# The pass that finds the maxima of the attention scores runs between the expert tiles

## What was changed

The first pass of the attention (the maxima) moves into the expert block. A fixed plan puts its 180 entries (11 units of each of the 16 groups, and one transpose of the maxima for each batch) into 112 of the 127 tile steps, from step 4 on, in the order of batches 1, 2, 3, 0. The mask is no longer a matmul: VectorE reads the scores in PSUM and a mask in SBUF with tensor_tensor_reduce, one instruction for each head and row tile, which adds, takes the maximum, and writes a bf16 tile that nothing reads. The expert block keeps two PSUM banks for gate and up alone, one for each of its other products, and three go to the scores; its loops are written out. All four batches of q and k are loaded in the expert block, and batches 1 to 3 once more in the attention block. The maxima go to DRAM once for a batch. The attention block keeps the second pass with five PSUM banks instead of two, masks two blocks of a bank by one matmul where there are two, and has its other steps set closer together.

```diff
     shared.qk_parts = dram("qk_parts_dram", [3, 2 * KD, P, T], BF16)
     shared.v_dram = dram("v_dram", [T, D])
-    shared.max_dram = dram("max_dram", [NG, 3, G, SEQ], BF16)
+    shared.max_dram = dram("max_dram", [BATCH, 3, HEADS, SEQ], BF16)
...
+PASS_ORDER = [b % BATCH for b in range(1, BATCH + 1)]
+MUNITS = [(3, [h]) for h in range(G)] + [(2, [h]) for h in range(G)] + [(1, [0, 1]), (1, [2, 3]), (0, [0, 1, 2, 3])]
+
+
+def maxima_plan(tiles):
+
+    entries = []
+    for k, b in enumerate(PASS_ORDER):
+        for r in range(GPB):
+            entries += [("max", k, b, r, c, heads) for c, heads in MUNITS]
+        entries.append(("turn", k, b, None, None, None))
+    first, rate = 4, (8, 5)
+    plan = [[] for _ in range(tiles)]
+    for n, entry in enumerate(entries):
+        plan[first + n * rate[1] // rate[0]].append((n, entry))
+    return entries, plan
+
...
-    bank = shared.bank
-    psX, psGU, psH, psY = bank[0:2], bank[2:4], bank[4:6], bank[6:8]
+    bank, q_rows, k_rows, max_dram = shared.bank, shared.q_first, shared.k_first, shared.max_dram
+    psX, psGU, psH, psY, bS = bank[0], bank[1:3], bank[3], bank[4], bank[5:8]
...
-        token = sb("token", [P, 2], U32)
-        token_ready, waited = sem("token_ready"), sem("ewaited")
+        mx = sb("mx", [P, 2, HEADS, TPB])
+        junk = sb("junk", [P, 3, SEQ], BF16)
+        negm = sb("negm", [HEADS * TPB, 3, P], BF16)
...
+            def maxima_out(kk):
+                sp.wait_ge(m_part3, kk + 1)
+                sp.dma_start(max_dram[PASS_ORDER[kk]].rearrange("a h (c t) -> (h c) a t", t=P), negm[:]).then_inc(m_out, 16)
+                if kk == BATCH - 1:
+                    sp.wait_ge(m_out, 16 * BATCH)
+                    sp.dma_start(q_rows[ROWS:ROWS + 3], max_dram[PASS_ORDER[kk]]).then_inc(shared.max_in, 16)
+
...
+            for m in range(PER_HALF):
+                load(m)
+            sp.wait_ge(ones_made, 1)
+            sp.dma_start(k_rows[ROWS:ROWS + 3].rearrange("a h (c t) -> a (h c) t", t=P), repeat(ones[:].unsqueeze(1), 1, HEADS * TPB)).then_inc(shared.ones_in, 16)
+            loaded, turned, done = PER_HALF, 0, 0
+            for s in range(N + 3):
+                if s >= 3:
+                    store(s - 3, (s - 3) % 2)
+                if turned < BATCH and done > last_turn[turned]:
+                    maxima_out(turned)
+                    turned += 1
+                if loaded < len(loads) and (loaded < 2 * PER_HALF or done >= half_read(loads[loaded][0])):
+                    load(loaded)
+                    load(loaded + 1)
+                    loaded += 2
+                done += len(plan[s]) if s < N else 0
+            assert loaded == len(loads) and turned == BATCH
             sp.wait_ge(y_stored[0], 16 * ((N + 1) // 2))
             sp.wait_ge(y_stored[1], 16 * (N // 2))
...
         def _(pool):
-            def load(j, b, use):
-
-                wait(pool, x_in[b], 16 * use)
-                pool.sem_inc(waited, 1)
-                pool.tensor_copy(token[:, b:b + 1], slot_token[:, bass.ds(j, 1)]).then_inc(token_ready, 1)
-                pool.wait_ge(token_ready, j + 1)
-                pool.sem_inc(waited, 1)
+            def gather(j):
                 wait(pool, xt_done, j - 1)
-                pool.sem_inc(waited, 1)
-                pool.indirect_dma_start(out=xg[:, b, :], out_offset=None, in_=shared.xn_dram,
-                                        in_offset=bass.IndirectOffsetOnAxis(ap=token[:, b:b + 1], axis=0)).then_inc(x_in[b], 16)
-
-            for j in range(3):
...
+            def scores(n, entry):
+
+                kind, kk, b, r, c, heads = entry
+                wait(pe, s_read, n - 2)
+                bk = bS[n % 3]
+                if kind == "turn":
+                    pe.wait_ge(s_read, n)
+                    pe.transpose(bk[0:HEADS * TPB, 0:P], mx[:, kk % 2].rearrange("p h c -> p (h c)"), ident).then_inc(s_done, 1)
+                    return
+                if r % (GPB // KD) == 0 and (c, heads) == MUNITS[0]:
+                    pe.wait_ge(half_in[r * KD // GPB], 16 * 2 * len(QPART) * (kk + 1))
+                w = P * (c + 1)
+                for i, hd in enumerate(heads):
+                    hh = G * r + hd
+                    mm = pe.matmul(bk[:, i * w:(i + 1) * w], q_rows[0:ROWS, hh, c * P:(c + 1) * P], k_rows[0:ROWS, hh, 0:w],
+                                   start=True, stop=True)
+                mm.then_inc(s_done, 1)
...
+            for s in range(N + 3):
+                extra = plan[s] if s < N else []
+                if s >= 3:
+                    turn_h(s - 3)
+                if s < N:
+                    turn_x(s)
+                for n, entry in extra[0:1]:
+                    scores(n, entry)
+                if 1 <= s <= N:
+                    gate_up(s - 1, expert(s - 1))
+                if s < N:
+                    pe.reg_load(number[s % REGS], tile_expert[0:1, s:s + 1])
+                for n, entry in extra[1:]:
+                    scores(n, entry)
+                if s >= 3:
+                    down(s - 3, expert(s - 3))
...
+            def part1(n, kk):
+                act.wait_ge(s_done, n + 1)
+                wait(act, m_out, 16 * kk)
+                nc.scalar.activation(negm[:, 0, :], bS[n % 3][0:HEADS * TPB, 0:P], ACT.Copy, scale=-1.0).then_inc(m_part1, 1)
+
...
+            def maxima(n, entry):
+                kind, kk, b, r, c, heads = entry
+                bk = bS[n % 3]
+                if kind == "turn":
+                    dve.wait_ge(m_part1, kk + 1)
+                    dve.scalar_tensor_tensor(out=mrest[:], in0=bk[0:HEADS * TPB, 0:P], scalar=-1.0, in1=negm[:, 0, :],
+                                             op0=ALU.mult, op1=ALU.subtract).then_inc(s_read, 1)
+                    dve.wait_ge(s_read, n + 1)
+                    dve.tensor_copy(negm[:, 1, :], mrest[:]).then_inc(m_part2, 1)
+                    dve.wait_ge(m_part2, kk + 1)
+                    dve.tensor_tensor(negm[:, 2, :], mrest[:], negm[:, 1, :], ALU.subtract).then_inc(m_part3, 1)
+                    return
+                dve.wait_ge(s_done, n + 1)
+                w = P * (c + 1)
+                for i, hd in enumerate(heads):
+                    ins = dve.tensor_tensor_reduce(junk[:, n % 3, i * w:(i + 1) * w], bk[:, i * w:(i + 1) * w], mask[:, SEQ - w:SEQ], 1.0, NEG,
+                                                   ALU.add, ALU.max, mx[:, kk % 2, G * r + hd, c:c + 1])
+                ins.then_inc(s_read, 1)
+
+            dve.memset(ones[:], 1.0).then_inc(ones_made, 1)
+            dve.memset(mask[:, 0:SEQ - P], 0.0).then_inc(mask_made, 1)
+            dve.tensor_copy(mask[:, SEQ - P:SEQ], constant(shared, "future")).then_inc(mask_made, 1)
+            dve.wait_ge(mask_made, 2)
+            for s in range(N + 3):
+                extra = plan[s] if s < N else []
+                if s < N:
+                    copy_xT(s)
+                for n, entry in extra[0:1]:
+                    maxima(n, entry)
+                if 1 <= s <= N:
+                    gated(s - 1)
+                if s >= 3:
+                    copy_y(s - 3)
+                for n, entry in extra[1:]:
+                    maxima(n, entry)
 
 
 def attention_block(nc, shared):
 
...
-            sp.dma_start(ks[1][ROWS:ROWS + 3], ks[0][ROWS:ROWS + 3]).then_inc(ones_in, 16)
-            for g in range(LEAD):
-                max_rows(g)
...
+            sp.dma_start(ks[1][ROWS:ROWS + 3], ks[0][ROWS:ROWS + 3]).then_inc(ones_copied, 16)
+            load_qk(1, 0)
+            load_qk(1, 1)
             sp.dma_start(w_o[:], A["woT"].rearrange("(p k) n -> p k n", k=KD)).then_inc(wo_in, 16)
...
-                if k % GPB == 1 and k > GPB and (k + 3) // GPB < BATCH:
-                    load_qk((k + 3) // GPB, 1)
+            for t in range(2, NT):
...
+            def values(t):
+                s, r, b = t // GPB, t % GPB, t % 2
+                if r == 0:
+                    pool.wait_ge(v_in[s], 16)
+                wait(pool, pv_done, t - 1)
+                pool.tensor_copy(vpad[:, b, :, :, 0:HD],
+                                 vraw[:, s, :, G * HD * r:G * HD * (r + 1)].rearrange("p j (h d) -> p j h d", d=HD)).then_inc(vpad_ready, 1)
+
+            def gather(t):
+                b = t % 2
                 wait(pool, combined, t - 1)
-                pool.sem_inc(cwaited, 1)
-                pool.tensor_copy(idx[:, b, :], slot[:, bass.ds(t, 1), :].rearrange("p a j -> p (a j)")).then_inc(cidx_ready, 1)
+                pool.tensor_copy(idx[:, b, :], slot[:, t, :]).then_inc(cidx_ready, 1)
                 pool.wait_ge(cidx_ready, t + 1)
-                pool.sem_inc(cwaited, 1)
                 for j in range(TOPK):
                     pool.indirect_dma_start(out=gath[:, b, j, :], out_offset=None, in_=shared.slots_y,
                                             in_offset=bass.IndirectOffsetOnAxis(ap=idx[:, b, j:j + 1], axis=0)).then_inc(gathered[b], 16)
...
+
```

(125 more changed lines are left out.)

220 lines of the change are left out of this document (63 added, 157 removed).

## The computation

```python
# x: (4, 512, 256)
xn = _layernorm(x)
# attention: 16 heads of 16
q, k = _apply_rope(q), _apply_rope(k)
scores = jnp.einsum('bhqd,bhkd->bhqk', q, k) / np.sqrt(HEAD_DIM)
causal = jnp.tril(jnp.ones((S, S), dtype=bool))
scores = jnp.where(causal, scores, -jnp.inf)
attn = jax.nn.softmax(scores, axis=-1)
out = jnp.einsum('bhqk,bhkd->bhqd', attn, v)
attention = out.transpose(0, 2, 1, 3).reshape(B, S, 256) @ Wo.T
# experts: 32, each token goes to 6 of them
g = jnp.einsum('th,ehm->etm', xf, gate_w)
u = jnp.einsum('th,ehm->etm', xf, up_w)
eo = jnp.einsum('etm,emh->eth', jax.nn.silu(g) * u, down_w)
routed = jnp.einsum('te,eth->th', combine, eo)
shared = jax.nn.silu(xf @ sh_gate_w) * (xf @ sh_up_w) @ sh_down_w
result = x + attention + (routed + shared)
```

## Where the time went without the edit

| | |
|---|---|
| median of 3 runs | 760.62 us (760.45 to 765.01) |
| the profiled execution's own time | 762.75 us |
| its span | 760.9 us |
| PE busy over the span | 675.3 us (89%) |
| DVE busy | 446.7 us (59%) |
| POOL busy | 359.8 us (47%) |
| ACT busy | 282.8 us (37%) |

### One profiled run, no edit

How to read it: one execution, slowest core, us unless ns; L and a number is a source line. 1 busy time by engine, 2 the same in 40 slices (tenths; PEclk the granted TensorE clock), 3 DMA queues, 4 the chain that set the end, 5 groups by cost and what they waited for, 6 DMA issues and landing times. The chain is left out here.

```text
span 760.9 us, 15197 instructions
## 1 busy us (share of the span) xinstructions
PE 675.3 (89%) x3844; PEld 459.8 (60%) x3846; DVE 446.7 (59%) x1028; ACT 282.8 (37%) x611; POOL 359.8 (47%) x545
## 2 busy tenths in 40 slices
PE   4999788881999999999999999996769799889986
PEld 4744465551777777777777777773435365455543
DVE  6599687771344444444444444445858778778641
ACT  2332465654222222222222222220236455445660
POOL 1033699995444444444444444424235463454620
PEclk9999899995899999999999999996779999999997
DMA  7575488984355433333333332433995897793320
GB/s 235 165 144 107 145 232 263 263 252 130 118 158 156 132 107 102 104 103 103 103 104 104 103 107 96 95 89 110 123 141 123 146 163 142 144 189 88 101 63 28
DMA packets 87972, 102.37 MB, mean 135 GB/s; under 512 B 10895, under 2 KB 77423, under 8 KB 87935
## 3 DMA queue, kind: packets, MB, share of 16 engines
q1 hardware_dynamic: 75058, 70.60, 36.9%
q0 software_dynamic: 10704, 29.24, 15.8%
q10 hardware_dynamic: 2176, 2.10, 0.9%
HBM read 70.33 MB, written 31.52 MB: 134 GB/s over the span
## 5 line engine op out<-in xcount | busy, mean ns | idle before, releaser
L852 POOL DMA_INDIRECT xg<-xn_dram,token x127 | 123.9, 976 | 161.9 <-PE bank L867 159.1
L874 PE MATMUL bank<-w_gu,exT 128*128 x508 | 174.6, 467 | 0.0
L890 PE MATMUL bank<-w_dn,ehT 88*128 x508 | 130.8, 379 | 1.1 <-ACT ehT L923 1.1
L948 DVE TENSOR_TENSOR eh<-bank,esilu 128x176 f32<-128x176 f32 x127 | 43.4, 342 | 142.7 <-ACT esilu L928 142.7
L1308 DVE TENSOR_REDUCE mx<-bank 128x1 f32<-128x512 f32 (+3 forms) x176 | 107.9, 633 | 20.6 <-PE bank L1137 19.9
L890 PEld LDWEIGHTS bank<-w_dn,ehT 88*128 88x128 f32 x508 | 96.2, 190 | 35.0 <-issue 1.5
L1108 POOL DMA_INDIRECT gath<-slots_y_dram,cidx x96 | 92.3, 962 | 37.4 <-issue 24.4
L874 PEld LDWEIGHTS bank<-w_gu,exT 128*128 128x128 f32 x508 | 88.9, 195 | 27.5 <-issue 1.0
L1255 ACT ACTIVATE pt<-bank 128x512 f32<-128x512 f32 x128 | 75.8, 597 | 65.5 <-PE bank L1158 55.5
L928 ACT ACTIVATE esilu<-bank 128x176 f32<-128x176 f32 x127 | 40.3, 318 | 134.9 <-PE bank L874 134.9
L923 ACT ACTIVATE ehT<-bank 88x256 f32<-88x256 f32 x127 | 48.3, 380 | 102.3 <-PE bank L883 102.3
(11 more groups left out here) (148 smaller groups left out, 967.1 us busy)
## 6 DMA issues: line engine op xcount, KB each, us to landing
slots_y_dram<-ey SPq DMA_DIRECT2D x127, 128.0 KB, 1.7
qk_parts_dram<-front SPq DMA_DIRECT2D x24, 256.0 KB, 2.7
front<-qk_parts_dram SPq DMA_DIRECT2D x48, 128.0 KB, 3.4
w_dn<-in_down_w_dram SPq DMA_DIRECT2D x4, 1408.0 KB
w_gu<-in_gate_w_dram SPq DMA_DIRECT2D x16, 352.0 KB, 4.0
w_gu<-in_up_w_dram SPq DMA_DIRECT2D x16, 352.0 KB, 4.4
q_second<-qk_parts_dram SPq DMA_DIRECT2D x24, 128.0 KB, 7.4
k_second<-qk_parts_dram SPq DMA_DIRECT2D x24, 128.0 KB, 8.4
```

The lines of the kernel that those rows point to most:

```text
L852: pool.indirect_dma_start(out=xg[:, b, :], out_offset=None, in_=shared.xn_dram, in_offset=bass.IndirectOffsetOnAxis(ap=token[:, b:b + 1], ...
L874: mm = pe.matmul(psGU[b][:, 0:2 * M].rearrange("p (g m) -> p g m", g=2), xT[:, b, k, :], w_gu[:, :, bass.ds(e, 1), k, :].rearrange("p g e ...
L890: mm = pe.matmul(psY[b][:, 0:D], hT[:, b, k, :], w_dn[:, bass.ds(e, 1), k, :].rearrange("p e n -> p (e n)"), start=(k == 0), stop=(k == 1))
```

## A guess before measuring

TensorE was taken to bound the expert block and GpSimd the shortened attention block. From 760.6 us, plus 60 in the expert block and minus 77 in the attention block, gave about 743 us, range 715 to 774.

## Timing with the edit

Change in run time: +5.0%.

The changed kernel took 799.95 us (median of 4 runs, 799.52 to 802.07) against 761.02 us for the kernel before: a ratio of 1.0505, 95% interval 1.0465 to 1.0546. The prediction was 743 us, at most 774.

The account below looks back on a forecast made before the run.

Parts of the forecast that it names:

- +60 us in the expert block: Expert block: moved score matmuls, single PSUM banks and transpose stalls lengthen it by 60 us, from 308 to 368.
- -77 us in the attention block: Attention block: without the maxima pass it shrinks from 247 us to 170 us, a gain of 77.
- The step on the moved matmuls: Expert block, TensorE: 34 us of columns plus half of 28 us of weight loads, 48 us, 2.9 us for each of 112 steps.
- The further 12 us in the expert block: Expert block: waits from one bank instead of two for three products and a stall at each of four transposes.
- The step on the fused instruction: Expert block, VectorE: 256 fused instructions take about 125 us; about 2.2 us of work a step, under TensorE's 2.9.
- The way to 780 us: Expert block: fused instructions take about 190 us, VectorE sets 3.3 us steps, block grows 97 us; slower by over 1%: 0.19.
- the 170 us for the attention block: Attention block: GpSimd limits at 140 us for 16 groups, plus 4 us opening, about 20 us tail and some contention.
- 6 us for contention: Attention block: allowance of 6 us for second q and k loads contending with the gathers.
- this opening and this coupling: Attention block: dropping three group openings with DRAM round trips and the coupling of both passes counted towards the 77 us gain.

## Review

### Why the prediction was wrong: the block that lost work did not get as short as its engines allowed

The prediction was 743 us, from +60 us in the expert block and -77 us in the attention block. The kernel took 799.95 us. The expert block came out as forecast (+61.4 us up to its last down product, the last step of its last tile), the attention block gave back 24.6 us. The whole miss is there.

**The main cause of the slower kernel.** The score matmuls were moved from a block that could not get much shorter into a block where TensorE has hardly any idle time (2.7 of 320.5 us). There the 127 tiles take 368.9 us instead of 320.4, +48.5 us, and the start of the block came 12.9 us later; the attention block took 219.8 us instead of 244.4. That makes +36.8 us of span. With reductions over 128 columns only, VectorE had 50 us less to do and the tiles still took 367.0 us, so the +48.5 us are not VectorE's. 40 of them are more busy time of TensorE (317.8 to 358.0 us), 8 are idle time (2.7 to 11.0 us), most of it at transposes that wait for gathered tokens (1.6 to 8.2 us).

**The step on the moved matmuls was right in kind, its exact figure partly luck.** The estimate was 34 us of columns and half of 28 us of weight loads, 48 us; the tiles took 48.5 us more, but TensorE's busy time grew by 40, and waits for tokens that the estimate did not have made up the rest. It also took a tile at 2.43 us, 308 us over all 127; from first to last down product a tile takes 2.52 us (320.4 over 127). The sum does not use that figure.

**The further 12 us in the expert block were right in size and wrong in kind.** They were forecast as stalls from single PSUM banks and the four transposes of the maxima. They were the opening: 18 loads of 128 KB issued around the first token gathers, at a DMA share of 0.9 between 160 and 206 us. With these loads put behind the stores, and the maxima begun six tiles later, the first down product came at 194.2 us instead of 209.0, and the kernel took 785.3 us.

**The step on the fused instruction was a little low and did not matter.** It was put at 125 us of VectorE time. It took 117.4 us for the 256 operations and 21.3 us for 256 reads of the accumulator, 138.7 us. The Trainium skill (VectorE: DVE Perf Modes, "Two Vector instructions with no wait between them") has it that an operation which also writes out its accumulator is two instructions; the trace agrees, with 83 ns for each second one. The way to 780 us that the prediction named, VectorE setting a step of 3.3 us, did not happen; 799.95 us came by another way, which it did not name.

**The step that failed is the 170 us for the attention block.** It was a sum of GpSimd's own pace: 4 us of opening, 140 us for 16 groups of gathers, 20 us of tail and 6 us for contention. Measured, in the same terms: 8.6 us of opening, 188.4 us from the first gather's start to the last one's end, 22.8 us of tail, together 219.8 us. Opening and tail missed by 7 us, the stretch of the gathers by 42. GpSimd was busy 103 us in the block, about as the prediction had it; beyond its pauses between gathers it stood waiting, 31 us for TensorE, 20 for VectorE's additions and 11 for v rows. Of the 48 us above the 140 that the gathers were given, 10 to 14 are their pace: they stretched over 150 us where the additions waited for nothing, and over 154 us where the q and k loads were missing. The other 34 to 38 us come from late rows and what waits behind them, to which the prediction gave the 6 us for contention.

**What held it is a ring of in-order queues, and late DMA pushes it.** VectorE makes six additions for each token tile, in order ahead of the next normalisation; they wait for gathered rows and for base rows. TensorE's transposes wait for the normalisation, ScalarE and GpSimd wait for TensorE, and new gathers and base loads are issued only when additions two tiles back are done. In the first 77 us of the block the DMA engines were busy all the time, most of it with q and k of the next batches; base loads took 17 and 19 us to land, and VectorE waited 124 us for rows in all. Each side of this was taken away alone:

| changed kernel, attention block | block | opening, gathers, tail | kernel |
|---|---|---|---|
| as it is | 220 us | 8.6, 188.4, 22.8 | 799.95 us |
| no q and k loads | 185 us | 8.4, 153.8, 22.5 | 768.4 us |
| all loads, additions wait for no rows | 170 us | 8.0, 150.2, 11.7 | 750.1 us |
| additions one group later, all else whole | 195 us | 9.1, 164.7, 21.0 | 776.7 us |

The long stretch of the gathers needs both, the loads and the waits in VectorE's order: with either of them gone it falls from 188 us to 150 to 154. (In the third row new gathers and base loads do not wait for the additions either.) With all traffic and no waits of the additions the block takes 170 us, at a DMA share of 0.87. So neither TensorE, ScalarE, GpSimd nor the DMA engines needed more than that; the coupling did. That this is just the predicted 170 us is in part chance: the gathers took longer than forecast and the tail shorter, as the last normalisation no longer stood behind the last additions. With the 22.5 us of tail that remained where only the loads were missing, the same block would take about 181 us, an estimate from these rows. The error was to price each engine by its rate and the DMA by 6 us, and not to ask what each in-order queue has in front of the operation that others wait for.

**Why before did not suffer as much.** There the same q and k loads cost 24 us (738.3 us without them), against 32 us in the changed kernel. The likely reason, argued and not tested, is that the opening of the maxima pass and groups of about 10 us of TensorE work hid part of the DMA time, which came to light when that work moved away. The prediction counted this opening and this coupling as pure gain. But this is only 8 us. With the loads left out of both kernels the changed one is still 30 us slower (768.4 against 738.3): its attention block then takes 185 us against 220, which gives back 35 us, and its expert block, opening included, costs about 61.

**What stays open.** In the run whose additions waited for nothing, gathers and base loads also no longer waited for additions. Of the 50 us that it gave, the order of VectorE alone is shown to be worth 25. Of the other 25, some 10 are the shorter tail of that run, and some 15 may be more of the same or the two-tile buffers. The clock has a share in the block too, which no run separates: for the same matmuls TensorE was busy 148.6 us at a mean granted clock of 0.79 in the changed kernel, and 138.8 us at 0.89 where the additions waited for nothing. The two gains with the whole computation, about 23 us for later additions and 15 us for later first loads, were not run together; their sum would bring the kernel to about 762 us, level with before, by estimate only.

The Trainium skill (DMA: Bandwidth & Descriptors, "Issuing engines are not separate DMA queues") says that transfers started by the sync engine, ScalarE or GpSimd all end up on the same 16 DMA engines and interleave. The trace agrees: the first gathers, issued by GpSimd from 586.5 us on, served an addition only at 606.35 us while the sync engine's 24 loads kept the DMA share at 0.96.

### What to carry to other kernels

Work moved out of a stage is worth its own time only if that stage has nothing else behind it: look what it hid (here DMA traffic and handoffs) and read the waits of the stage as it will be without it. Work moved into a stage whose engine is busy without a gap lengthens the stage by nearly all of its time, here by 48.5 us for 34 us of columns and their weight loads. When no engine of a stage is busy throughout, look at in-order queues: an operation that others wait for should not stand behind one that waits for a transfer; one group more between a gather and its use gave 25 us here for a shift of one index.

### What the runs showed of the hardware

The q and k loads cost more DMA time than their bytes suggest. In the DMA view of the changed kernel's attention block (queue, packets, MB, share of 16 engines):

```profile
q1 hardware_dynamic: 15178, 14.28, 39.8%
q0 software_dynamic: 4608, 12.59, 25.4%
```

and of the block without the loads:

```profile
q0 software_dynamic: 4608, 12.59, 24.4%
q1 hardware_dynamic: 4854, 4.77, 8.3%
```

Of 220 and 185 us these are 87.6 and 15.4 us on the sync queue, so 72 us of all 16 engines for 9.5 MB, 132 GB/s; the gathers moved 12.6 MB in 45 to 56 us, 225 to 280 GB/s. The packets differ: 0.92 KB in the mean for the q and k loads (9.51 MB in 10,324), 2.7 KB for the gathers (12.59 MB in 4,608). The loads of q and k also write 16 partitions each, the gathers 128; which of their differences costs the time was not tried.

The fused mask-and-max took 680, 547, 417 and 285 ns for 512, 384, 256 and 128 columns, and 83 ns more for each read of the accumulator. A plain reduce of 512 columns had taken 683 ns. Fusing the mask cost VectorE only the accumulator reads and the loss of instructions over several heads, and took the mask's matmuls off TensorE.
